# A transformer block on eight cores: the two cores of a batch get unequal shares of queries and keys

### What is the reference?

```python
# x: (4, 2048, 2048) f32; 16 heads of 128; feed-forward width 5632
def attn(X, Wq, bq, Wk, bk, Wv, bv, Wo, bo):
    Q = (X @ Wq.T + bq).reshape(B, S, H, 128) * scale
    K = (X @ Wk.T + bk).reshape(B, S, H, 128) * scale
    V = (X @ Wv.T + bv).reshape(B, S, H, 128)
    scores = where(causal, einsum('bqhd,bkhd->bhqk', Q, K), -inf)
    out = einsum('bhqk,bkhd->bqhd', softmax(scores), V).reshape(B, S, D)
    return out @ Wo.T + bo
def ffn(x):                     # W = (wq - 128) * scale_of_output_row
    return (silu(x @ Wgate.T) * (x @ Wup.T)) @ Wdown.T
x = x + attn(layernorm(x), ...)
x = x + ffn(layernorm(x))
```

### Which lines change?

There are now two programs in one, chosen by the parity of the core. Even cores own query tiles 0 to 8 (1,152 rows) and need only the nine key tiles 0 to 8. Odd cores own tiles 9 to 15 (896 rows) and need all 16. Query tiles are contiguous, so tile j of a core sees exactly `first + j + 1` tiles of keys, and the mask is one 128-column block. Matmuls over own rows are 384 columns wide on even cores and 448 on odd ones (512 before).

Moreover:

- a projection is issued in two halves of eight matmuls, spread evenly over the slots;
- in the last head the slots are filled with the first 14 of 16 partial products of the first column block of the output projection; the last two follow later;
- the load of the V weights comes before x tile 2, the K and Q weights of head 0 after x tile 3, those of head 1 ahead of the second V weights; the first block of Wo is loaded after head 12's fill;
- the residual comes in four column blocks instead of eight row tiles;
- even cores go through the feed-forward in six groups (8, 8, 8, 8, 6, 6 hidden tiles), odd cores in four (12, 10, 12, 10) as before.

```diff
-QT = [[7], [6, 0], [5, 1], [4, 2], [3]]
-def width(j):
-    return 256 * (j + 1)
+ROLES = [
+    Role(first=0, no=9, nt=9, kw=384, qw=384,
+         qt=[[8, 6], [7, 5, 1], [4, 3, 2, 0]], groups=[[6, 7, 8], [3, 4, 5], [0, 1, 2]], av_slot=[3, 4, 4],
+         vshare=[2, 2, 2, 2, 1, 3, 2, 2, 2, 3, 2, 2, 2, 0, 0],
...
+         gt=[0, 8, 16, 24, 32, 38, 44]),
+    Role(first=9, no=7, nt=16, kw=512, qw=448,
+         qt=[[6], [5], [4], [3], [2], [1], [0]], groups=[[3, 4, 5, 6], [0, 1, 2]], av_slot=[7, 8],
+         vshare=[4, 3, 3, 3, 3, 4, 4, 4, 4, 4, 4, 4, 4, 0, 0],
...
+         gt=[0, 12, 22, 34, 44]),
+]
+    def width(self, j):
+        return 128 * (self.first + j + 1)
+    def fill_b(self):
+        out = [[[], []] for _ in range(self.nslot + 2)]
+        vs = [("v", b, i) for b in range(1, 4) for i in range(self.nt)]
+        for h in range(H):
+            if h < H - 1:
+                fs = [("k", h + 1, p) for p in range(self.kp)] + [("q", h + 1, p) for p in range(self.qp)]
+                n = self.vshare[h]
+                fs, vs = fs + vs[:n], vs[n:]
+                npos = 2 * self.ns if n else 2 * self.ns - 1
+            else:
+                fs = [("o", 0, tt) for tt in range(self.no)]
+                npos = 2 * self.ns + 3
+            units = [(f, half) for f in fs for half in range(2)]
+            for pos in range(npos):
+                k = h * self.ns + pos // 2
+                out[k][pos % 2] += units[pos * len(units) // npos:(pos + 1) * len(units) // npos]
+        return out
...
+        self.oseq = [(1, tt, 0) for tt in range(self.no)]
+        for tt in range(self.no):
+            self.oseq += [(2, tt, 0), (0, tt, OH)]
+        self.oseq += [(3, tt, 0) for tt in range(self.no)]
...
+            for i in range(r.nt):
+                if i == 2:
+                    s.wait_ge(wvl, 16)
...
+        def pool_share(g, r, m):
+            load_wv(g, m, 0)
+            g.wait_ge(xl[3], 16)
+            load_wk(g, m, 0)
+            load_wq(g, m, 0)
...
+            load_wk(g, m, 1)
+            g.wait_ge(pj_mm, r.pj[("q", 0, r.qp - 1)] + 1)
+            load_wq(g, m, 1)
+            g.wait_ge(pj_mm, r.pj[("v", 0, r.nt - 1)] + 1)
+            load_wv(g, m, 1)
...
+                if h == 12:
+                    g.wait_ge(pj_mm, r.pj[("v", 3, r.nt - 1)] + 1)
+                    g.wait_ge(av_mm, r.avn[(11, len(r.groups) - 1)] + 1)
+                    load_wo(g, m, 0)
...
         def pe_program(t):
+            with t.If(t.partition_id() % 2 == 0):
+                pe_share(t, ROLES[0], first)
+            with t.Else():
+                pe_share(t, ROLES[1], last)
```

More of the change, by code:

```diff
@@ L18 @@
 NCH = 16
-NT = 16
-NO = 8
 NHT = 44
+NSL = 22
 SCL = float(128.0 ** -0.25)
@@ L86, with __post_init__, t_parts, avs @@
[L86 to L99, removed]
+OH = 14
+@dataclass
+class Role:
+    first: int
+    no: int
+    nt: int
+    kw: int
+    qw: int
+    qt: list
+    groups: list
+    av_slot: list
+    vshare: list
+    fa: list
+    gt: list
+    def __post_init__(self):
+        self.ns = len(self.qt)
+        self.nslot = self.ns * H
+        self.kp = self.nt * 128 // self.kw
+        self.qp = self.no * 128 // self.qw
+        self.own = self.no * 128
+        self.all = self.nt * 128
+        self.gs = [t // 2 for t in self.gt]
+        self.ngrp = len(self.gt) - 1
+        self.tb = [0]
+        for k in range(self.nslot):
+            self.tb.append(self.tb[-1] + len(self.qt[k % self.ns]))
+        self.pb, self.part_end, self.tile_end, n = [0], {}, {}, 0
+        for k in range(self.nslot):
+            parts = self.t_parts(k)
+            self.pb.append(self.pb[-1] + len(parts))
+            for p, part in enumerate(parts):
+                for j, _, _, _ in part:
+                    n += 1
+                    self.tile_end[(k // self.ns, j)] = n
+                self.part_end[(k, p)] = n
+        self.ncopy = n
+        self.avn = {}
+        for k in range(self.nslot + 2):
+            for f in self.avs(k):
+                self.avn[f] = len(self.avn)
+        self.fb = self.fill_b()
+        self.pj = {}
+        for fs in self.fa:
+            for f in fs:
+                self.pj[f] = len(self.pj)
+        for k in range(self.nslot + 2):
+            for f in self.ends(k, 0) + self.ends(k, 1):
+                if f[0] != "o":
+                    self.pj[f] = len(self.pj)
+        self.npj = len(self.pj)
+        self.oseq = [(1, tt, 0) for tt in range(self.no)]
[4 more added lines that the diff above has]
+        return 128 * (self.first + j + 1)
+    def t_parts(self, k):
+        blocks, c0 = [], 0
+        for j in self.qt[k % self.ns]:
+            blocks += [(j, c0, kt) for kt in range(self.width(j) // 128)]
+            c0 += self.width(j)
+        parts = []
+        for b in range(0, len(blocks), 8):
+            part = []
+            for j, c0, kt in blocks[b:b + 8]:
+                if part and part[-1][0] == j:
+                    part[-1][3] += 1
+                else:
+                    part.append([j, c0, kt, 1])
+            parts.append(part)
+        return parts
+    def avs(self, k):
+        out = []
+        for g, s in enumerate(self.av_slot):
+            h, r = divmod(k - s, self.ns)
+            if r == 0 and 0 <= h < H:
+                out.append((h, g))
+        return out
[8 more added lines that the diff above has]
+                npos = 2 * self.ns if n else 2 * self.ns - 1
+            else:
+                fs = [("o", 0, tt) for tt in range(self.no)]
[4 more added lines that the diff above has]
+                out[k][pos % 2] += units[pos * len(units) // npos:(pos + 1) * len(units) // npos]
+        return out
+    def ends(self, k, pos):
+        return [f for f, half in self.fb[k][pos] if half]
@@ L102, in build_nc @@
+@dataclass
+class Maps:
+    h1: object
+    xa: object
+    at: object
+    xt: list
+    vt: list
+    pt: list
+    wv: object
+    wk: object
+    wq: object
+    kb: list
+    qb: list
+    pb: list
+    bo: object
+    wo: list
+    gu: list
+    wd: list
+    sd: object
+    gh: list
+    a: list
+ARENA = 209408
 def build_nc():
@@ L152, in build_nc @@
         xl = [sem(f"x_loaded{i}") for i in range(4)]
-        rl = [sem(f"res_loaded{i}") for i in range(NO)]
+        rl = [sem(f"res_loaded{dm}") for dm in range(4)]
         wql, wkl, wvl = sem("wq_loaded"), sem("wk_loaded"), sem("wv_loaded")
@@ new lines, in build_nc @@
+        last = Maps(
+            xa=f32(0, 57344), h1=b16(0, 65536), vt=[b16(94208, 16384), b16(126976, 16384)],
+            pt=[b16(143360, 16384), b16(159744, 9216)],
+            at=b16(65536, 28672), xt=[f32(a, 8192) for a in (65536, 73728, 81920, 143360)],
+            wv=b16(110592, 16384), wk=b16(172032, 4096), wq=b16(176128, 4096),
+            kb=[b16(180224 + i * 4096, 4096) for i in range(2)], qb=[b16(188416 + i * 1792, 1792) for i in range(2)],
+            pb=[b16(192000 + i * 4096, 4096) for i in range(2)], bo=b16(200192, 4096),
+            wo=[b16(a, 16384) for a in (94208, 110592, 126976, 143360)],
+            gu=[b16(a, 8192) for a in (57344, 180224, 172032)],
+            wd=[b16(a, 12288) for a in (94208, 110592, 126976, 143360)], sd=b16(139264, 4096),
+            gh=[f32(a + i * 1792, 1792) for a in (106496, 122880) for i in range(2)],
+            a=[b16(155648 + i * 1792, 1792) for i in range(9)] + [b16(192000 + i * 1792, 1792) for i in range(3)])
@@ L261, in sp_program @@
-            for n in range(32):
-                dm, tt = n // 8, n % 8
-                s.wait_ge(d_ev, 96 + n + 1)
+            s.wait_ge(pj_mm, r.npj)
+            rows = x_in.ap()[r.first * 128:r.first * 128 + r.own, :].rearrange("(t p) d -> p t d", p=128)
+            for dm in range(4):
+                s.dma_start(out=res(r, m, dm), in_=rows[:, :, dm * 512:(dm + 1) * 512]).then_inc(rl[dm], 16)
+            nd = 4 * r.no
+            for n in range(nd):
+                dm, tt = n // r.no, n % r.no
+                s.wait_ge(d_ev, (r.ngrp - 1) * nd + n + 1)
@@ L485, in dve_program @@
-            dve_norm(v, NT + NO - 1, xa[:, 7 * 2048:8 * 2048])
-            for i in range(3):
-                dve_convert_gu(v, i)
+            for k in range(r.nslot + 2):
+                if k < r.nslot:
+                    dve_max(v, r, k)
+                for part in range(2):
+                    if 1 <= k <= r.nslot and part < len(r.t_parts(k - 1)):
+                        dve_copy_p(v, r, m, k - 1, part)
+                    for kind, _, tt in r.ends(k, part):
+                        if kind == "o":
+                            dve_o_part(v, r, m, tt)
+                    if part == 0 and k < r.nslot:
+                        dve_scale(v, r, m, k)
@@ new lines, in dve_share @@
+            for n, (dm, tt, _) in enumerate(r.oseq):
+                if dm == 3:
+                    if tt == 0:
+                        dve_convert_gu(v, m, 0)
+                    else:
```

(212 more changed lines are left out.)

676 lines of the change are left out of this document (271 added, 405 removed), and 3 rows, old and new, of the table fa.

### Where does the old version spend its time?

How to read it: one execution, slowest core, us unless ns; L and a number is a source line. 1 busy time by engine, 2 the same in 40 slices (tenths; PEclk the granted TensorE clock), 3 DMA queues, 4 the chain that set the end, 5 groups by cost and what they waited for, 6 DMA issues and landing times.

```text
span 1933.0 us, 24262 instructions; the slowest of 8 cores (1927.1 to 1933.0 us)
## 1 busy us (share of the span) xinstructions
PE 1813.5 (94%) x9483; PEld 887.8 (46%) x9664; DVE 759.4 (39%) x1071; ACT 398.2 (21%) x612; POOL 89.8 (5%) x114
## 2 busy tenths in 40 slices
PE   0997999999999999858999999999999999999999
PEld 0543555555555554433454444444444444444444
DVE  2823444444444444573463421233224331233323
ACT  1533333333333333421031100000000100000000
POOL 0000000000000000033000000000000000000000
PEclk9998999999999999978999999999999999999999
DMA  8614111311131113177533342254325534135313
GB/s 193 219 32 71 23 22 23 66 23 23 23 66 23 22 31 102 22 112 173 107 71 72 66 88 44 55 98 87 67 55 105 95 74 80 36 63 107 65 55 121
DMA packets 23871, 139.11 MB, mean 72 GB/s; under 512 B 3408, under 2 KB 3536, under 8 KB 11984
## 3 DMA queue, kind: packets, MB, share of 16 engines
q0 software_dynamic: 14688, 103.82, 30.2%
q1 hardware_dynamic: 9072, 33.73, 4.9%
HBM read 232.95 MB, written 8.39 MB: 125 GB/s over the span
## 4 chain that ended last, share of the span: by engine, by line
PE 92%; DMA 3%; DVE 2%; issue 2%; ACT 0%; SPq 0%; DVEq 0%; ACTq 0%; POOLq 0%
PE PS L704 31%; PE PS L620 29%; PE PS L718 16%; PE PS L683 6%; PE PS L652 3%; PE PS L669 3%; PE PS L637 3%; DMA R<-x 2%; PE PS L586 1%; DMA R<-wkp 1%; PE PS L639 1%; DVE R L399 1%; DVE SM L369 0%; ACT R L535 0%; DVE BNS L349 0%
## 5 line engine op out<-in xcount | busy, mean ns | idle before, releaser
L704 PE MATMUL PS<-R 128*128 128x512 bf16 x2759 | 606.6, 379 | 4.8 <-DVE R L441 1.7
L620 PE MATMUL PS<-R 128*128 128x512 bf16 x2537 | 578.4, 381 | 13.2 <-DMA R<-wkp 11.7
L704 PEld LDWEIGHTS PS<-R 128*128 128x128 bf16 x2816 | 275.6, 98 | 335.1 <-issue 4.4
L620 PEld LDWEIGHTS PS<-R 128*128 128x128 bf16 x2560 | 248.2, 98 | 289.5 <-issue 17.0
L718 PE MATMUL PS<-R 128*128 128x512 bf16 x1380 | 303.1, 379 | 2.8 <-DVE R L441 1.4
L369 DVE TENSOR_REDUCE SM<-PS 128x1 f32<-128x2048 f32 (+7 forms) x128 | 169.2, 1353 | 150.9 <-PE PS L639 148.8
L577 ACT ACTIVATE R<-PS,SGP 128x512 f32<-128x512 f32 x88 | 60.5, 687 | 766.5 <-PE PS L704 766.5
L718 PEld LDWEIGHTS PS<-R 128*128 128x128 bf16 x1408 | 137.7, 98 | 167.7 <-issue 1.8
L535 ACT ACTIVATE R<-PS,SM 128x2048 bf16<-128x2048 f32 (+7 forms) x128 | 155.4, 1218 | 246.8 <-DVE SM L369 246.8
L399 DVE COPY R<-PS 128x1024 bf16<-128x1024 bf16 (+1 forms) x192 | 102.6, 555 | 232.2 <-PE PS L652 232.0
L451 DVE TENSOR_TENSOR R<-R,PS 128x512 f32<-128x512 f32 x128 | 88.1, 688 | 254.8 <-PE PS L718 254.8
(11 more groups left out here) (42 smaller groups left out, 619.0 us busy)
## 6 DMA issues: line engine op xcount, KB each, us to landing
R<-x SPq DMA_DIRECT2D x24, 1024.0 KB, 6.7
R<-wgp POOLq DMA_DIRECT2D x22, 1024.0 KB, 7.5
R<-wup POOLq DMA_DIRECT2D x22, 1024.0 KB, 7.5
R<-wdp POOLq DMA_DIRECT2D x8, 1536.0 KB, 12.1
R<-wdp POOLq DMA_DIRECT2D x8, 1280.0 KB, 9.4
R<-wvp POOLq DMA_DIRECT2D x4, 2048.0 KB, 16.1
R<-wkp POOLq DMA_DIRECT2D x16, 512.0 KB, 5.0
R<-wqp POOLq DMA_DIRECT2D x16, 512.0 KB, 5.1
```

The costliest lines, as they stand in the source:

```text
L620: m = t.matmul(bank(6 + n % 2), lhs, rhs, start=(c == 0), stop=(c == NCH - 1))
L704: m = t.matmul(bank(2 * up + half), w[:, w0:w0 + 128], h2F[:, c * 1024 + half * 512:c * 1024 + (half + 1) * 512], start=(c == 0), stop=(c ...
```

### How fast was the old version?

| what | value |
|---|---|
| measured time, median of 3 | 1934.54 us (1934.3 to 1934.89) |
| the profiled execution's own time | 1934.55 us |
| its span, slowest core (core 2) | 1933.0 us |
| spans of the other cores | 1927.1 to 1931.4 us |
| granted TensorE clock, mean of each core | 0.985 to 0.988 |
| busy PE / DVE / ACT / POOL | 94% / 39% / 21% / 5% |
| chain that ended last | PE 92%, DMA 3%, DVE 2%, issue 2% |

### What happened to the run time?

Change in run time: -6.2%.

The kernel takes 1813.5 us where it took 1934.4: the ratio is 0.9378, with a 95% interval of 0.9359 to 0.9396. It is faster by 121 us, but the time lies 5.5 us beyond the upper end of the range I gave.

A forecast was written before the change was run, and what follows sets the result against it. TensorE was taken as the bound. On an odd core, first stage 142, attention 707, early output 21, bubbles 8, remaining output 76, layer norm 10, feed-forward 805 and tail 6 gave 1775; predicted 1776 us, range 1757 to 1808.

The forecast's parts named there:

- first stage: Start of an odd core, V weights and second key load issued earlier: ends at 142 us, near 158 before.
- narrow matmuls cost by their columns: All matmul stages: 256- and 128-column matmuls cost by columns, from 0.2165 us a unit in a softmax head.
- odd cores set the time: Whole kernel: odd cores end at 1775 us, even cores at 1725, so the odd ones decide.
- The way to slower that I named: Even cores' gate/up: 384-column matmuls costing as much as 512 add 230 us, landing at 1955; slower had chance 0.03.
- the last heads: End of attention on odd cores: about 8 us of bubbles, where one slot's softmax chain nearly fills the slot.
- heads 0 to 12: Attention on odd cores, first thirteen heads: 622 us, at 0.2165 us a unit.
- heads 13 and 14, no V left to compute: Attention on odd cores, two heads without V work: 70 us, at the full head's 0.2165 us a unit.
- last head, with 98 output matmuls: End of attention on odd cores: 44 us, including 21 of advanced output projection and 8 of bubbles.
- rest of output projection, second layer norm: After attention on odd cores: 350 units of output projection, 76 us, plus layer norm 10 us.
- feed-forward and tail: Last stage on odd cores: 3,696 units at 0.218 us, 805 us, plus a tail of 6 us.
- the 40 us lost around the last head: TensorE time lost to idling or reduced clock between 830 and 900 us before the change: most of it goes.
- what the early output projection is worth: Last head of odd cores: 98 units of output projection, 21 us, advanced into it, leaving 350 units for later.

### Why was the prediction right on the direction and 38 us too low?

**The main cause.** The uneven division is what makes the kernel faster. I count in units, a unit being the columns of one matmul of 512, which costs 0.215 us. The core that decides had 8,320 units before and has about 7,850 now, because an odd core owns 896 rows in the feed-forward, the queries and the output projection, instead of 1,024, and pays for it with a few more scores only. The feed-forward shows it directly: 4,224 units and 919.5 us before (the window below: its length, then TensorE's busy time), 3,696 units and 820.0 us now.

```profile
1013.50:1933.00 919.50, 908.64 (x4139) 413.05 (x4222) 277.11 (x290) 62.86 (x91) 31.18 (x53) 1.00 0.38 75
```

These are 99.5 us less. Up to the first scores of the last head the slowest core takes 4 us more than before (839.5 against 835.8 us): an odd core has more scores there, 116 units or 25 us, but its first stage ends 7 us earlier and the wait of 11.7 us for the second key weight is gone. The last head is 12 us longer (66.1 against 54.3), and the stage between it and the feed-forward 37 shorter (86.1 against 123.4), since 21 us of output products were moved ahead into the head. With the gate and up matmuls alone made 512 columns wide again, 64.5 us were lost, 74.2 of busy time less 10.2 of waits. With the order of the first loads and the output projection put back as they were, and the division kept, the kernel took 1839.3 us: 95 of the 121 us are still there, and TensorE's busy time on the slowest core is 86.8 us below that of before (1813.5 to 1726.7). By columns, the 470 units that are gone cost 101 us. Smaller parts of the change are in the 95 as well (projections spread over the slots, three of the four bias additions behind the last head); no run measures them by themselves.

**Right: narrow matmuls cost by their columns.** I read this off a head of before, which mixes widths and cost 0.2165 us a unit, and it carried the sum. Gate/up matmuls took 0.2154 us at 512 columns, 0.1905 at 448, 0.1632 at 384. The way to slower that I named, 384 columns as dear as 512, did not come.

**Right: odd cores set the time.** 1805 to 1812 us against 1782 to 1787. But I gave the even cores 1725: on core 2 the feed-forward took 1043 us as reckoned (1035 and a tail), the heads 532 instead of 479. TensorE waited there 15.9 us for the evacuation of K and Q projections and 13.2 for that of weighted values, and 13.4 at the first output addition. It cost nothing, as odd cores were later still.

**The steps, for an odd core.** The second column is what went into the predicted sum, the third what the stages of the profiled core took. The 8 us of idle time that I gave "the last heads" stand with the last one. The cuts lie up to 1.4 us off the first scores of a head; from scores to scores, heads 13 and 14 take 78.5 us, and the last head takes 66.1 from its scores to its end. The first stage ends with the first scores; before, they came at 145.4 us, and the wait for the second key weight followed, which I had counted into this stage.

| stage | predicted, us | measured, us | off by |
|---|---|---|---|
| first stage | 142 | 138.4 | -3.6 |
| heads 0 to 12 | 622 | 624.0 | +2.0 |
| heads 13 and 14, no V left to compute | 70 | 76.1 | +6.1 |
| last head, with 98 output matmuls | 44 | 67.1 | +23.1 |
| rest of output projection, second layer norm | 86 | 86.1 | +0.1 |
| feed-forward and tail | 811 | 820.0 | +9.0 |
| sum | 1775 | 1811.7 | +36.7 |

**Wrong, and the step that failed: the last head.** I wrote that most of the 40 us lost around the last head would go, and gave the last heads 8 us of idle time, for 44 us in all. It came to 67.1 us for work that costs 36 by its columns, so waits and matmuls at the lower clock took some 30 us, not 8. Before, the last head took 54.3 us for 13 us of columns, some 41 lost; of these about 12 went, not most. The last head makes up 23 of the 37 us by which the sum was too low. I had seen that filling the head with output products gives TensorE work. I had not asked what those products need: VectorE must add each to the residual, before it goes on with the softmax behind it. The residual shares its memory with the normalised input, and so it can't be loaded before the last projection. It leaves together with some 9 MB of other loads and takes 26 us. VectorE stood 12.1 us, TensorE 9.2, and the granted clock fell to 0.50 behind it. With that one block loaded ahead of the others it landed in 7.4 us, the kernel took 1803.4 us, 10 less, and the head 55 us. The other 11 above my 44 stayed. TensorE waited 8.7 us in that head, 5.5 for VectorE and 3.2 for ScalarE: the chain of scores, maximum and exponential in each slot, which the output matmuls, at most 14 in a slot, don't cover. That this chain is all of the 11 was not shown, nor how they divide between slots.

**Wrong by size: what the early output projection is worth.** I let 21 us of output products go into a head in which TensorE would otherwise be idle. Without them there the kernel took 1826.0 us, so they bring 12.5. They move the 21 us out of the later stage, but lengthen the last head by 6.4 us on the profiled core (66.1 against 59.7); the two profiled executions lie 15.4 us apart, the medians 12.5.

**Wrong: heads without V work.** I used the 0.2165 us a unit of a full head for heads 13 and 14, which have no V left to compute. The trace of before had the answer: there such heads came every 38.1 us (scores of their second slot at 732.46, 770.56 and 808.65) for 154 units, which is 0.247 each. With 162 units on an odd core they came every 39.3 us, 0.242 a unit, where I had 35.

**Not seen: the conversions.** The diff converts two blocks of down weights ahead of the third product of a group, where before each product had one. I took the feed-forward's rate from before and did not look at this line. A conversion is 1.75 + 3.36 = 5.1 us of VectorE, two in a row are 10.2, and an odd core's product lasts 24 us, not 27.6, with the gate and up conversions (1.25 each) in it as well. TensorE waited 11.8 us for VectorE in seven waits, before 1.7. With one a product again it waited 4.0 and the kernel took 1804.7 us, 8.8 less.

**Right: the loads at the start.** The wait of 11.7 us for the second key weight is gone, and with the old order it is back as 14.8; that run took 1826.6 us, 13 more. TensorE's own start moved little: 27.9 us until its first transposes against 30.1. My 38 us for the idle start of the kernel before lay between its first transposes, at 30.1, and the next, at 45.1.

### What carries over to other kernels?

When two workers share a job of unequal cost, count what each streams through the engine that bounds them, unit by unit, and move whole tiles until the two sums meet; here 6% less work on the slower one gave most of 5% of the time. When idle slots are filled with work from later, follow that work to its end: the engine that takes its result runs in order, and if the result needs a load, the wait for that load lands in the middle of the stage that was to be filled. Ahead of such a point, send the one load that is waited for first and hold the rest back.

### What did the runs show of the hardware that I had not expected?

A scaling on VectorE, SBUF to SBUF in bf16, does not get on while GpSimd adds two SBUF tensors; what VectorE reads from PSUM does. While one such addition ran in the changed kernel (871.07 to 878.04 us), a maximum over PSUM took 1.89 us and a copy from PSUM 0.69, as elsewhere. In the kernel before, GpSimd ran four additions in a row from 836.9 to 853.0 us, and the scaling that began at 841.7 took 11.91 us where 128x1792 elements took 0.69:

```profile
841.66 11.91 DVE L381 TENSOR_SCALAR R<-R,SM 128x2048 bf16<-128x2048 bf16 x1
858.15 0.69 DVE L381 TENSOR_SCALAR R<-R,SM 128x1792 bf16<-128x1792 bf16 x1
```

```profile
836.87 16.14 POOL L325 TENSOR_TENSOR R<-R 128x2048 f32<-128x2048 f32 x4
```

TensorE waited 11.2 us for it, in the last head. So part of what I had booked as a head without filling was this. The change has one addition in the last head, where a scaling took 3.25 us and ended 0.4 us after the addition, and the other three after it; without the output products there, a scaling took 6.94 us. The Trainium skill says it in "SBUF — State Buffer", section "SBUF: two separate sides": the pair of ports that GpSimd shares with VectorE, for those VectorE instructions that need it, is locked for a whole instruction of whichever starts first, and the other one is blocked. The traces agree, and show more: the scaling began while the second of the four additions (4.0 us each) ran and was held until the last was over. No run here measured what the change gains from moving the additions.

The three widths of matmul cost so nearly by their columns that a sum over the program gave a stage within half a per cent where TensorE was hardly left waiting: 622 us reckoned and 624.0 measured for thirteen heads, in which it was busy for 621.5.
